# Three gate products of a gated delta-rule scan step, each cut in two half runs inside levels 1, 2 and 4

## The edit

Gate products 0, 1 and 2 of chunk a no longer run whole. Product 0 was ahead of the query transposes and level 1, product 1 behind level 2, product 2 behind level 4. Now the first four matmuls of a product run between half 0 and half 1 of level 1, 2 or 4, and the other four behind half 1. The bank of a product has its place in the ring between the two halves. ScalarE's silu of product 0 moves behind its evictions of level 1; the silus of products 1 and 2, and all of product 3, keep their places. The first step, which has no level, runs the products whole. The arithmetic and the instructions are the same in number.

```diff
--- before.py
+++ after.py
@@ -701,24 +701,22 @@
         r, l, a = s, s + 1, s + 2
         rec, lev, pre = 0 <= r < NT, 0 <= l < NT, 0 <= a < NT
 
-        def level(n):
-            return [(w, l, n, x) for x in (0, 1) for w in LEVEL[n]] if lev else []
+        def level(n, g=None):
+            mid = [("G", a, g)] if pre and g is not None else []
+            return [(w, l, n, 0) for w in LEVEL[n]] + mid + [(w, l, n, 1) for w in LEVEL[n]] if lev else mid
 
         f = [("E", a, i) for i in range(4)] + [("kc", a, i) for i in (0, 1)] if pre else []
         f += level(0)
-        f += [("G", a, 0)] if pre else []
         f += [("qt", l)] if lev else []
-        f += level(1)
+        f += level(1, 0)
         f += [("KS", r, i) for i in range(4)] if rec else []
-        f += level(2)
-        f += [("G", a, 1)] if pre else []
+        f += level(2, 1)
         f += [("vt", l, i) for i in (0, 1)] if lev else []
         f += [("khT", a), ("kbT", a)] if pre else []
         f += [("U", r, i) for i in range(4)] if rec else []
         f += level(3)
         f += [("KK", a, i) for i in range(4)] if pre else []
-        f += level(4)
-        f += [("G", a, 2)] if pre else []
+        f += level(4, 2)
         f += level(5)
         f += [("O", r, i) for i in range(4)] + [("KU", r, i) for i in (0, 1)] if rec else []
         f += [("QK", l, i) for i in range(4)] + [("PT", l), ("X", l, 0), ("X", l, 1)] if lev else []
@@ -890,7 +888,7 @@
     def ps_tensor(T_):
         pe, ve, ac, po = PE["ps"], VE["ps"], AC["ps"], POOL
 
-        def level(l, n):
+        def level(l, n, mid=None):
 
             M, N = (m_t, n0_t) if n == 0 else (ml_t[(n - 1) % 2], nl_t[(n - 1) % 2])
             P = p_t0[(n - 1) % 2]
@@ -915,6 +913,10 @@
                             lhsT, rhs = {"L.M": (Nb, Mb), "L.N": (Mb, Nb), "L.P": (Nb, P[ps_, cs])}[w]
                             mm = T_.matmul(bank(*f)[ps_, hs(q)], lhsT, rhs, start=True, stop=True)
                     mm.then_inc(*pe.done(*f))
+                if mid and x == 0:
+                    gate(*mid, (0, 1, 2, 3))
+            if mid:
+                gate(*mid, (4, 5, 6, 7))
 
         def decays(a):
 
@@ -930,16 +932,18 @@
                                    start=False, stop=q == 3)
                 mm.then_inc(*pe.done("E", a, i))
 
-        def gate(a, n):
-            if n == 0:
+        def gate(a, n, ks=range(NCH)):
+            if n == 0 and ks[0] == 0:
                 T_.wait_ge(*ld_xn[a % 2](a))
                 T_.wait_ge(*w_gate.end())
-            bank_free(T_, "G", a, n)
-            for k in range(NCH):
+            if ks[0] == 0:
+                bank_free(T_, "G", a, n)
+            for k in ks:
                 o = k * 2048 + n * 512
                 mm = T_.matmul(bank("G", a, n), xnb_t[a % 2][:, hs(k, 128)], gw_t[:, o:o + 512],
                                start=(k == 0), stop=(k == NCH - 1))
-            mm.then_inc(*pe.done("G", a, n))
+            if ks[-1] == NCH - 1:
+                mm.then_inc(*pe.done("G", a, n))
 
         def keys(a):
             T_.wait_ge(*ld_k0[a % 2](a))
@@ -1097,16 +1101,15 @@
                 decays(a)
             if lev:
                 level(l, 0)
-            if pre:
+                query_transposes(l)
+                level(l, 1, (a, 0) if pre else None)
+            elif pre:
                 gate(a, 0)
-            if lev:
-                query_transposes(l)
-                level(l, 1)
             if rec:
                 state_products(r)
             if lev:
-                level(l, 2)
-            if pre:
+                level(l, 2, (a, 1) if pre else None)
+            elif pre:
                 gate(a, 1)
             if lev:
                 value_transposes(l)
@@ -1119,8 +1122,8 @@
             if pre:
                 key_products(a)
             if lev:
-                level(l, 4)
-            if pre:
+                level(l, 4, (a, 2) if pre else None)
+            elif pre:
                 gate(a, 2)
             if lev:
                 level(l, 5)
@@ -1165,13 +1168,13 @@
                 decay_exps(S, a)
             if lev:
                 level(l, 0)
-            if pre:
-                silu(a, 0)
-            if lev:
                 S.wait_ge(*pe("qt", l))
                 S.wait_ge(*(ve("ssk", a) if pre else ve("ssq", l - 1)))
                 S.activation(sq_t, bankb("qt", l), AF.Square).then_inc(*ac.done("out", "qt", l))
                 level(l, 1)
+            if pre:
+                silu(a, 0)
+            if lev:
                 level(l, 2)
             if pre:
                 silu(a, 1)
```

## The computation

```python
def step(S, inp):
    qt, kt, vt, bt, gt = inp
    S = S * jnp.exp(gt)[..., None, None]
    v_new = (vt - jnp.einsum('bhk,bhkv->bhv', kt, S)) * bt[..., None]
    S = S + jnp.einsum('bhk,bhv->bhkv', kt, v_new)
    o = jnp.einsum('bhk,bhkv->bhv', qt, S)
    return (S, o)
_, oT = jax.lax.scan(step, S0, (qT, kT, vT, bT, gT))   # H=16, DK=64, DV=128
...
gate = (x @ g_w.T).reshape(B, T, H, DV)                # 1024 -> 2048
o = o * jax.lax.rsqrt(jnp.mean(o * o, -1, keepdims=True) + NORM_EPS) * o_norm_w
o = o * jax.nn.silu(gate)
```

## Where the time went without the edit

| what | value |
|---|---|
| measured time, median of 3 | 2577.4 us |
| span of the profiled execution, slowest core (core 2) | 2574.2 us |
| spans of the 8 cores | 2543.5 to 2574.2 us |
| mean granted TensorE clock of that core | 0.884 |
| TensorE matmul busy | 2061.2 us (80%) |
| VectorE busy | 1585.8 us (62%) |
| ScalarE busy | 1241.0 us (48%) |
| GpSimd busy | 456.6 us (18%) |
| gate products (L940) | 449 records, 146.9 us busy, 483 ns a matmul |
| 900 to 1000 us, in the scan: TensorE, VectorE, ScalarE busy | 77.19, 70.24, 63.87 us, clock 0.78 |

### Its profile

One profiled execution on the slowest core, in us unless ns is written; L12 is line 12 of the kernel. 1 busy time (PEld: TensorE's weight loads), 2 busy tenths in 40 slices (PEclk: granted clock), 3 DMA queues, 4 the chain that ended last, 5 costly groups with the idle time before them and its releaser, 6 DMA issues.

```text
span 2574.2 us, 57014 instructions; the slowest of 8 cores (2543.5 to 2574.2 us)
## 1 busy us (share of the span) xinstructions
PE 2061.2 (80%) x21714; PEld 1231.7 (48%) x21828; DVE 1585.8 (62%) x2029; ACT 1241.0 (48%) x1725; POOL 456.6 (18%) x455
## 2 busy tenths in 40 slices
PE   4998767877877777674888888944899999999997
PEld 3443345655655555543555555622344444444443
DVE  4898967777777677543666666522555545545552
ACT  5889756667666666422444443401333333333331
POOL 0012013113122123103444444410000000000000
PEclk8999978788878778776899999976999999999998
DMA  8786445455454455768778777763122121121111
GB/s 211 180 203 172 83 141 142 129 148 147 149 146 129 131 144 141 157 187 230 213 230 235 244 227 220 219 168 134 33 62 62 42 68 56 42 72 52 34 41 41
DMA packets 281094, 351.70 MB, mean 137 GB/s; under 512 B 205952, under 2 KB 207360, under 8 KB 273664
## 3 DMA queue, kind: packets, MB, share of 16 engines
q1 hardware_dynamic: 241120, 168.66, 24.3%
q0 software_dynamic: 32800, 129.06, 18.7%
q10 hardware_dynamic: 6912, 50.33, 5.6%
HBM read 264.89 MB, written 86.32 MB: 136 GB/s over the span
## 4 chain that ended last, share of the span: by engine, by line
PE 42%; DVE 28%; issue 13%; ACT 9%; DMA 4%; SPq 3%; DVEq 1%; ACTq 0%; POOL 0%; POOLq 0%
PE banks L2006 9%; PE banks L1993 9%; DVE cv_sb L547 6%; PE banks L916 6%; PE banks L940 4%; PE banks L1548 4%; DVE rb_sb L803 3%; DVE vo_sb L1701 2%; DVE gl_sb L1711 1%; DVE h_sb L2171 1%; SPq L1500 1%; DMA x3f_sb<-x_sb 1%; ACT g_sb L2074 1%; PE banks L1008 1%; ACT e_sb L786 1%
## 5 line engine op out<-in xcount | busy, mean ns | idle before, releaser
L1993 PE MATMUL banks<-tg_sb,xqT_sb 128*128 128x512 fp8e4 x1024 | 244.2, 382 | 27.7 <-ACT g_sb L2074 27.7
L1993 PE MATMUL banks<-tu_sb,xqT_sb 128*128 128x512 fp8e4 x1024 | 241.9, 379 | 0.0
L547 DVE SCALAR_TENSOR_TENSOR cv_sb<-pre_sb,convs_sb,cv_sb 128x2048 f32<-128x2048 f32 x96 | 225.7, 2351 | 17.8 <-ACT cv_sb L461 8.4
L2006 PE MATMUL banks<-td_sb,hT_sb 128*128 128x512 fp8e4 x1024 | 228.2, 382 | 7.2 <-DMA hT_sb<-h_sb 7.2
L2171 DVE SCALAR_TENSOR_TENSOR h_sb<-banks,xs_sb,g_sb 128x512 bf16<-128x512 f32 x128 | 94.6, 749 | 191.6 <-ACT g_sb L2074 134.0
L865 POOL TENSOR_TENSOR es_sb<-e_sb,c_strict_sb 128x2048 f32<-128x2048 f32 x16 | 72.1, 4504 | 597.0 <-ACT rk_sb L790 597.0
L2074 ACT ACTIVATE g_sb<-banks,xs_sb 128x512 bf16<-128x512 f32 x128 | 84.8, 685 | 182.0 <-PE banks L1993 138.5
L1993 PEld LDWEIGHTS banks<-tg_sb,xqT_sb 128*128 128x128 bf16 x1024 | 97.5, 98 | 148.5 <-issue 39.7
L2006 PEld LDWEIGHTS banks<-td_sb,hT_sb 128*128 128x128 bf16 x1024 | 100.0, 98 | 126.8 <-issue 10.8
L940 PE MATMUL banks<-gw_sb,xnb_sb 128*128 128x512 bf16 x449 | 146.9, 483 | 16.4 <-issue 9.1
L1993 PEld LDWEIGHTS banks<-tu_sb,xqT_sb 128*128 128x128 bf16 x1024 | 100.3, 98 | 120.9 <-issue 0.3
(11 more groups left out here) (290 smaller groups left out, 4279.7 us busy)
## 6 DMA issues: line engine op xcount, KB each, us to landing
wf_sb<-wg ACTq DMA_DIRECT2D x16, 1024.0 KB, 5.2
wf_sb<-wu ACTq DMA_DIRECT2D x16, 1024.0 KB, 5.4
wf_sb<-wd ACTq DMA_DIRECT2D x16, 1024.0 KB, 5.7
wr_sb<-wg POOLq DMA_DIRECT2D x32, 512.0 KB, 7.1
wr_sb<-wu POOLq DMA_DIRECT2D x32, 512.0 KB, 6.6
wr_sb<-wd POOLq DMA_DIRECT2D x32, 512.0 KB, 6.4
xt_sb<-xtok SPq DMA_DIRECT2D x16, 512.0 KB, 4.8
xt_sb<-ffw POOLq DMA_DIRECT2D x16, 512.0 KB, 5.8
```

What stands on the lines that cost most here:

```text
L547: V.scalar_tensor_tensor(cv, pre[:, i:i + T], convs_t[:, jj * 4 + i:jj * 4 + i + 1], cv, OP.mult, OP.add).then_inc(*ve.done("cv", jj))
L1993: mm = T_.matmul(pb[bank], xqT_t[c % 2][:, k * 128:(k + 1) * 128], t[:, o:o + 512], start=(k == 0), stop=(k == NCH - 1))
L2006: mm = T_.matmul(pb[4 + half], hT_t[:, k * 128:(k + 1) * 128], td_t[:, o:o + 512], start=(k == 0), stop=(k == 31))
```

## Forecast, written ahead of the run

Each scan step was taken as bound by one chain: ScalarE exponentials, VectorE key products, TensorE levels, ScalarE evictions. 2.5 + 0.6 - 0.6 = 2.5 us a step, fifteen steps 38 us, gave 2615 us, range 2592 to 2640.

## Timing with the edit

The kernel now needs 1.9% more time.

The kernel became slower: 2627.9 us (median of four, 2621.85 to 2645.3) against 2578.34 us before (median of four), a ratio of 1.0189 with a 95% interval of 1.0127 to 1.0251. Some executions that count in the medians of this study have one die at a slightly lower clock, which widens the intervals, so small differences between kernels are read from the length of a scan step in the profiled execution, as a mean over all 8 cores.

The account below looks back on a forecast made before the run.

Parts of the forecast that it names:

- The stop stays, so work moved from ahead of it to behind it is added: Ahead of level 1, TensorE waits 4.6 us each for the key product; product 0, free there, moves behind onto the path.
- Product 0 on the path, taken as 2.5 us: In and behind level 1: product 0 costs between 1.67 and 3.19 us by clock, say 2.5 us a step.
- The silu's wait, about 1.1 us less a part: Ahead of level 2: late table load and silu add about 1.1 us, partly held by 0.70 us idle; counted as 0.6.
- 0.6 us given back by the ring: At level 1: first product no longer waits for kb, second needs only its first half; gives back about 0.6 us.
- Products 1 and 2 at nothing: Halving products 1 and 2 keeps their work where it was, with other products between; counted as nothing.
- Nothing later absorbs it: Later in a step nothing absorbs the loss, since ScalarE's later silu, transposes, U and level 3 evictions follow TensorE directly.
- The sum: Per step 2.5 + 0.6 - 0.6 = 2.5 us; fifteen steps with both a level and a gate product: 38 us.
- The rival: Filled gaps inside the levels keep TensorE's clock high and hide eviction waits: 2565 us; chance of over 0.2% faster 0.06.

## Looking back

### Why the direction and size came out, and which terms were off

The prediction was 2615 us, slower, in a range of 2592 to 2640 us; the measured time is 2627.9 us, with a ratio of 1.0189 (1.0127 to 1.0251).

**Main cause.** Gate product 0 and the table load of its silu used to run before VectorE's key product was ready, in time in which TensorE had to wait for it anyway; the change puts both behind that wait (the stop), on the path. A scan step takes 50.77 us instead of 47.71 us (means over the steps of all 8 cores in one profiled execution each). With product 0 back ahead of the stop and the silu's table loaded early it takes 47.94 us (ratio 1.0028), while the change's other two halved products alone leave it at 47.50 us (ratio 1.0016).

**The stop stays, so work moved from ahead of it to behind it is added.** This step held. Before the change the first product of level 1 waited for the key product, 4.89 us in the step shown; after it the second one waits, 4.51 us in the step shown, and product 0 comes behind that wait.

**Product 0 on the path, taken as 2.5 us.** The mechanism was right, the size low. I took about the middle between a product at the high clock (1.67 us) and one at the low clock (3.19 us). Both were rows with seven of the eight matmuls; where all eight are recorded, the kernel before has products of 1.90 us and of 3.60 us, so the middle itself is about 2.75 us. Run uncut behind level 1, product 0 took 3.05 us, and cut as in the change 1.89 and 1.12 us on a core with all eight records: from the key product to the state products TensorE was granted 0.56 to 0.59 of full clock in the kernels that have product 0 there, near the lower of its two levels, 1.2 of 2.4 GHz. That stretch grew by 2.61 us (3.71 to 6.32 us), about the product less the 0.5 us that the ring gives back.

**The silu's wait, about 1.1 us less a part.** The wait is 1.32 us after the change: 1.28 us of table load and 0.60 us of silu start 0.15 us behind the end of product 0, and only the state products, 0.86 us, run meanwhile. The page ScalarE: Activation LUTs of the Trainium skill, in its section What ACT_TABLE_LOAD costs, gives 1283 ns for the load, which the trace bears out with 1.28 us. The page adds a drain of about 1380 ns, 2.66 us in all. The trace differs there: in the step shown the load ends at 824.67 us and the activation starts at 824.68 us, and in the kernel with the early load the load starts 0.02 us behind the end of the activation ahead of it. Net of state products that now run at the high clock (0.86 us for 1.44 us in the steps shown), the stretch from the state products to level 2 grew by 0.84 us. I counted 0.6 us. The 0.70 us of idle time ahead of the state products that I thought might hold a part stands in about one step in ten of the kernel before; in the others level 1 and the state products follow each other without a stop.

**0.6 us given back by the ring** (the order in which results take the PSUM banks, by which level 1 needs less of the key product to start). With product 0 back and the table load early, the stretch from the key product to the state products is 0.50 us shorter than before. The term was right in that stretch and worth nothing in the end: the whole step is 47.94 us against 47.71 us, with later stretches longer at a lower clock. That the lower clock comes from the new order was not tested.

**Products 1 and 2 at nothing.** Held: with only these two in halves the kernel took 2574.55 us against 2572.85 us, ratio 1.0016 (0.9998 to 1.0034).

**Nothing later absorbs it.** Held nearly. The two stretches from level 2 to the products of keys with keys were 0.76 us shorter together (3.72 for 4.33 us, 6.91 for 7.06 us); the first of them ran at a clock of 0.97 instead of 0.89, as if the low clock behind the stop had been spent on product 0. The stretch behind the query products was 0.37 us longer, at 0.75 instead of 0.80. So the later stretches gave back 0.39 us, which the prediction had at nothing.

**The sum.** 2.5 us a step and 38 us were predicted, 3.06 us a step and 49.6 us measured (15 steps of the scan have both a level and a gate product). The mis-sized terms are product 0 (about 3.05 us for 2.5 us), the silu's wait (0.84 us for 0.6 us), the ring (0.50 us for 0.6 us) and the later stretches (0.39 us given back for nothing): 3.05 + 0.84 - 0.50 - 0.39 is 3.0 us. The rival, that filled gaps keep the clock high and win more than product 0, did not come. In the step before that is shown the levels had little to fill (TensorE was busy 3.50 of 3.66 us around level 2 and 9.96 of 10.43 us in the stretch with level 4), and the clock of the whole step fell from 0.813 to 0.779.

**The two parts do not add.** With the silu's table loaded early and product 0 left behind the stop, the step is 2.19 us shorter than after the change (48.58 us); with product 0 back ahead of the stop and the silu left late, 2.14 us (48.63 us); with both, 2.83 us (47.94 us). In the first case the low clock behind the stop falls on product 0, and the stretches from the state products to the products of keys with keys run at 1.00. In the second the clock is 0.70 in the stretch with level 2 and product 1 (5.15 us for 3.72 us), and the late silu still stops level 2 for 1.01 us. That the clock makes up all of this difference was read from the stretches and not tested by itself.

### What to carry to other kernels

Before independent work is moved to fill gaps, look at what it hides now: here the work that TensorE did while it would have waited anyway was free, and put directly behind that wait it was paid for in full, at the clock granted there (0.56 to 0.59 of full). What follows the moved work on another engine moves too, here a table load and the emptying of a PSUM bank. The table load could be put back early by itself with a one-column activation of the same function. Removing one of two such costs may seem to cure most of the loss; try each alone and both together, since their gains did not add here (2.19 and 2.14 us apart, 2.83 us together).

### What the runs showed of the hardware that was not expected

About half of the stop for the key product goes to an operation on 16 columns. VectorE's rb_sb, which the key product needs, takes 4.15 to 4.24 us for 128 x 16 elements in the traces of all seven kernels, and in the step shown it ends together with GpSimd's es_sb, which started before it. In the kernel after, GpSimd's and VectorE's timelines:

```profile
810.99 4.50 POOL L863 TENSOR_TENSOR es_sb<-e_sb,c_strict_sb 128x2048 f32<-128x2048 f32 x1 [40.11 <-ACT rk_sb L788]
...
811.36 4.16 DVE L801 TENSOR_TENSOR rb_sb<-rk_sb,beta_sb 128x16 f32<-128x16 f32 x1 [2.92 <-ACT rk_sb L790]
815.44 1.28 DVE L804 TENSOR_TENSOR kh_sb<-banks,rk_sb 128x512 bf16<-128x512 f32 x2
```

810.99 + 4.50 is 815.49 us and 811.36 + 4.16 is 815.52 us. TensorE waits in this step for 4.51 us, up to 817.66 us, so 2.4 us of its wait lie ahead of the end of rb_sb. The page SBUF — State Buffer of the Trainium skill, in its section SBUF: two separate sides, says that a VectorE operation with two inputs in SBUF and a GpSimd operation that reads SBUF share a pair of ports as an exclusive lock, which the one that starts first holds for its whole instruction. The two ends agree with it. No run here moved es_sb, so it is not shown that es_sb holds rb_sb up, nor that the stop would shrink without it.

The clock makes equal work unequal. In the steps shown the 16 state products took 1.44 us before, at a clock of 0.50, and 0.86 us after, at 1.00. A gate product with seven of its eight matmuls recorded took 3.19 us at 0.50 or 1.67 us at 1.00. The wait just before does not tell which: in the kernel before, product 0 at 816.18 us ran at 1.00 and product 0 at 1012.20 us at 0.50, with the same work ahead of them and waits of 1.10 and 0.82 us within it for the exponentials.
